# Shared network of a gated mixture kernel: groups of 512 tokens, one tile for the last 64 gate and up columns, h2 turned once, logits between the first tiles

## The chip, the core and the metric

The kernel runs on one core of a Trainium2 chip. The time is that of the device for one launch, in microseconds, as the median of several runs. Five engines work beside each other, each through its own queue in order: TensorE (PE: matrix products into the eight PSUM banks), VectorE (DVE), ScalarE (ACT), GpSimd (POOL) and SyncE (SP), which here only issues transfers. Semaphores order work between them.

## The reference

`x` is 2048 tokens of 512 numbers. Two gated residual blocks follow each other (D = H = 512):

```python
x = x + tanh(g_xattn) * xattn(layernorm(x), token_ids, ctx, ctx, ctx)  # one of 4 experts by token id
x = x + tanh(g_ffn)   * ffn(layernorm(x), gate_weight, Wg, Wu, Wd, Sg, Su, Sd)

def ffn(x):                                   # T = 2048 here
    scores = softmax(x @ gate_weight.T)       # 64 experts
    # best score of each of 8 groups; the 3 best groups stay; of their experts the 6 best
    topk_w, topk_i = top_k(masked scores, 6)
    # every (token, choice) gets its rank within its expert; slots past 191 all fall on slot 191
    out_e = (silu(rows @ Wg[e].T) * (rows @ Wu[e].T)) @ Wd[e].T      # 352 inner columns, 64 experts
    y = sum over the 6 choices of topk_w * out_e[slot]
    shared = (silu(x @ Sg.T) * (x @ Su.T)) @ Sd.T                    # 704 inner columns
    return y + shared
```

All is float32. The change lies in `shared`, in the logits, and in how the lists of the routed rows are made.

## The kernel before, in words

A float32 product is made of three products of rounded parts (`F32R`): each operand is split into hi (rounded by ACT) and lo (the rest, subtracted by VectorE), and TensorE adds hi*hi, hi*lo and lo*hi.

*Stage A* (to about 163 us) does the first block in 19 tiles of tokens, and scatters x1 and its normalised rows h2 to DRAM (`x1_rows`).

*Logits.* SP loads h2 again in four blocks of 512 tokens (L381, L383), the first in four pieces of 128 columns. TensorE turns them (`turnB`, L1454), ACT copies them (`hTf`, L630), TensorE multiplies them with the gate weights in plain float32 (`logit`, L1462) and turns the result back (`turn_logits`, L1470). VectorE copies both (L1021, L1024). The copies of h2 are then overwritten.

*Stage B* is the shared network, in eight groups of 256 tokens (`stepB`). For each group SP loads x1 and h2 once more (`b2_load`), TensorE turns h2 again (`turn_group`, L1482) and ACT and VectorE split it (`hiB`, `loB`). The 704 inner columns are six tiles, four of 128 and two of 96 (`MST`). For each tile TensorE makes gate and up, 24 matmuls of 256 columns (`gate_up`, L1356 to L1358), into two halves of one bank, and ACT and VectorE go through Silu (L649), product (L1210), hi (L653), lo (L1212) in turn. Tile m + 2 waits for the product of tile m. Then come the down products, 18 matmuls of 512 columns for each 128 tokens (`down`, L1503), and the residual on VectorE (`residB`, L1201).

*Routing* has no stage of its own. VectorE does it in small steps written out by hand between the tiles of stage B (`gaps`): group_best to prefixes in group 0, up to slot_number in group 1, to slot_parts in group 2, and in groups 3 to 5 the one-hots. TensorE adds `count` and `ranks` in group 1, `turn_over` after group 2 and one `list_tile` (L1544, six matmuls) for each 128 tokens. In group 1 `count` stands after tile 3, the copy of its result on VectorE after tile 4, and `ranks` after tile 5. One token tile's one-hots are 12 instructions of 128 columns (L1153, L1154), in a ring of four.

*Stage C* goes through the 64 experts. In step e TensorE does gate/up tile 0 of expert e, turns the rows of expert e + 1 (`turn_x`, L1558), does the down product of e - 1 (L1626, L1629) and tiles 1 and 2 of e (L1608, L1610). ACT and VectorE split the next weights meanwhile, and the turned rows in two instructions each (`hi_x`, `lo_x`, L1247). POOL gathers rows (L544) and adds results to `out` (L553). Weights come by SP, 2.1 MB an expert.

`keep_warm` (L1365) are matmuls without use that fill waits known in advance.

## Time and profile before

| | us |
|---|---|
| median of 3 runs | 1171.23 (1169.86 to 1171.71) |
| the profiled execution | 1171.25 |
| its span, first to last instruction | 1169.3 |
| TensorE busy in the span | 1107.2 (95%) |
| VectorE / ACT / POOL busy | 943.7 / 727.6 / 467.3 |
| from 0 to 156 | stage A, the second block's rows to 163 |
| from 166.1 to 199.3 | turning h2 and the logits |
| from 199.3 to 430 | stage B |
| from 430 to about 1130 | stage C |
| the rest | last slots, copies, last stores |

Spans of stages are read from the lines that TensorE runs. In the rows below "L1503" is line 1503 of the kernel. A busy time on TensorE is the union of its matmuls; each record includes the time in which the array fills and empties, so the mean of one (0.39 us for 512 columns) is longer than the distance between two.

### The profile page before, as it was taken

To read this page: it belongs to the slowest core of one execution; us is meant where nothing else is said; L and a number is where in the kernel's file an instruction comes from. 1 tells how busy PE (TensorE), PEld (TensorE's weight loads), DVE (VectorE), ACT (ScalarE), POOL (GpSimd) and SP (SyncE) were. 2 spreads that over 40 slices of the span, in tenths; PEclk is the share of its full clock that TensorE was granted. 3 is DMA by queue.
4 is the path that set the end of the run, shared out by engine and by line. 5 is a ranking of instruction groups with operands and counts; after the bars stand their busy time and mean duration, and the time that the engine had idled before them with its cause. 6 is when DMAs were issued, how large, how long until landed. Compare 5 with 4: busy or idle time off the path is not lost.

```text
span 1169.3 us, 24640 instructions
## 1 busy us (share of the span) xinstructions
PE 1107.2 (95%) x7124; PEld 1005.4 (86%) x7125; DVE 943.7 (81%) x2263; ACT 727.6 (62%) x1499; POOL 467.3 (40%) x362
## 2 busy tenths in 40 slices
PE   4999979999999999999999999999999999999982
PEld 4788865998888999999999999999999999999971
DVE  7687762766665359999999999999999999999961
ACT  3222243222111248888888888888888888888851
POOL 4455310000000104555555555655655654655533
PEclk9999989999999999999999999999999999999996
DMA  4463242022233538989889888999988989989838
GB/s 175 136 197 127 82 153 103 21 88 97 71 123 121 185 102 277 275 274 268 277 273 268 279 272 265 277 274 265 283 274 266 284 271 266 283 272 267 227 49 144
DMA packets 67159, 239.97 MB, mean 205 GB/s; under 512 B 10031, under 2 KB 12207, under 8 KB 58222
## 3 DMA queue, kind: packets, MB, share of 16 engines
q1 hardware_dynamic: 38158, 169.50, 42.3%
q0 software_dynamic: 28960, 69.96, 24.9%
q8 instruction: 22, 0.36, 0.1%
q14 instruction: 19, 0.16, 0.1%
HBM read 193.21 MB, written 48.36 MB: 207 GB/s over the span
## 4 chain that ended last, share of the span: by engine, by line
PE 85%; DVE 4%; DMA 2%; ACT 1%; issue 1%; POOL 1%; SPq 0%; ACTq 0%; POOLq 0%; DVEq 0%
PE PS L1608 24%; PE PS L1610 12%; PE PS L1626 11%; PE PS L1629 7%; PE PS L1503 6%; PE PS L1356 5%; PE PS L1358 5%; PE PS L1357 5%; PE PS L1558 4%; PE PS L1462 1%; DVE hot L1154 1%; DVE hot L1153 1%; DMA rows<-x_rows 1%; PE PS L1454 1%; PE PS L1482 1%
## 5 line engine op out<-in xcount | busy, mean ns | idle before, releaser
L1608 PE MATMUL PS<-xT,parts 128*128 128x384 f32 (+1 forms) x1536 | 431.1, 352 | 1.0 <-DVE guC L1264 1.0
L1610 PE MATMUL PS<-xT,parts 128*128 128x192 f32 (+1 forms) x1536 | 385.9, 251 | 0.0
L553 POOL DMA_INDIRECT out<-ot,tokc x128 | 224.9, 1757 | 277.7 <-ACT ot L731 216.4
L1608 PEld LDWEIGHTS PS<-xT,parts 128*128 128x128 f32 (+1 forms) x1536 | 274.6, 179 | 11.1 <-DVE guC L1264 1.3
L1610 PEld LDWEIGHTS PS<-xT,parts 128*128 128x128 f32 (+1 forms) x1536 | 278.4, 181 | 2.8
L1236 DVE TENSOR_TENSOR parts<-raw,parts 128x704 fp32r<-128x704 f32 x256 | 226.3, 885 | 4.9 <-ACT parts L684 0.4
L544 POOL DMA_INDIRECT xg<-token_rows,gtok x128 | 160.5, 1254 | 140.2 <-DVE gtok L1180 51.4
L684 ACT ACTIVATE parts<-raw 128x704 fp32r<-128x704 f32 x256 | 199.0, 779 | 0.0
L1626 PE MATMUL PS<-parts,actC 128*128 128x512 f32 (+1 forms) x576 | 169.4, 402 | 0.3 <-DVE actC L1277 0.3
L1242 DVE TENSOR_TENSOR parts<-raw,parts 128x512 fp32r<-128x512 f32 (+1 forms) x192 | 130.1, 678 | 0.1
L1626 PEld LDWEIGHTS PS<-parts,actC 128*128 128x128 f32 (+1 forms) x576 | 103.5, 189 | 19.7 <-DVE actC L1277 1.1
L695 ACT ACTIVATE parts<-raw 128x512 fp32r<-128x512 f32 (+1 forms) x192 | 120.2, 627 | 0.0
L1629 PE MATMUL PS<-parts,actC 128*128 128x512 f32 (+1 forms) x384 | 119.3, 392 | 0.0
L710 ACT ACTIVATE xlC<-PS 128x384 f32<-128x384 f32 (+1 forms) x192 | 92.8, 483 | 41.9 <-PE PS L1610 41.8
L1264 DVE TENSOR_TENSOR guC<-PS,xlC 128x384 f32<-128x384 f32 (+1 forms) x192 | 106.1, 553 | 14.2 <-ACT xlC L710 12.1
L1356 PE MATMUL PS<-hTg,parts 128*128 128x256 f32 (+1 forms) x384 | 109.7, 286 | 0.4 <-DVE acB L1210 0.4
L1357 PE MATMUL PS<-hTg,parts 128*128 128x256 f32 (+1 forms) x384 | 108.3, 282 | 0.0
L1358 PE MATMUL PS<-hTg,parts 128*128 128x256 f32 (+1 forms) x384 | 108.2, 282 | 0.0
L649 ACT ACTIVATE suB<-PS 128x256 f32<-128x256 f32 (+1 forms) x48 | 18.3, 382 | 129.3 <-PE PS L1358 129.2
L717 ACT ACTIVATE suC<-guC 128x192 f32<-128x192 f32 (+1 forms) x192 | 69.3, 361 | 31.3 <-DVE guC L1264 31.2
L1629 PEld LDWEIGHTS PS<-parts,actC 128*128 128x128 f32 (+1 forms) x384 | 72.1, 188 | 16.2
L723 ACT ACTIVATE actC<-acC 128x192 fp32r<-128x192 f32 (+1 forms) x192 | 69.2, 360 | 25.4 <-DVE acC L1271 19.3
(221 smaller groups left out, 1840.9 us busy)
## 6 DMA issues: line engine op xcount, KB each, us to landing
raw<-wgu SPq DMA_DIRECT2D x64, 1408.0 KB, 6.1
raw<-wdA SPq DMA_DIRECT2D x64, 512.0 KB, 4.8
raw<-wdB SPq DMA_DIRECT2D x64, 192.0 KB, 6.1
xrow<-x_rows SPq DMA_DIRECT2D x8, 1024.0 KB, 5.8
token_rows<-rows SPq DMA_DIRECT2D x4, 1152.0 KB, 10.8
raw<-ctxT SPq DMA_DIRECT2D x4, 1024.0 KB, 9.9
out<-xrow SPq DMA_DIRECT2D x8, 512.0 KB, 2.8
out<-fb POOLq DMA_DIRECT2D x8, 512.0 KB, 11.9
```

What stands on the lines that cost most here:

```text
L544: pool.indirect_dma_start(xg[0:n, par, c, :], None, token_rows, bass.IndirectOffsetOnAxis(ap=gtok[0:n, e, c:c + 1], axis=0), bounds_check= ...
L553: pool.indirect_dma_start(out, bass.IndirectOffsetOnAxis(ap=tokc[0:n, e, c:c + 1], axis=0), ot[0:n, par, c, :], None, bounds_check=T - 1, ...
L684: nc.scalar.activation(w_part(par, 0, lo, n, r), raw[0:r, par * WE + lo:par * WE + lo + n], ACT.Copy).then_inc(s_wghi, 1)
L1236: v.tensor_tensor(w_part(par, 1, lo, n, r), raw[0:r, par * WE + lo:par * WE + lo + n], w_part(par, 0, lo, n, r).bitcast(F32), ALU.subtract ...
L1242: v.tensor_tensor(w_part(par, 1, lo, n, r), raw[0:r, par * WE + lo:par * WE + lo + n], w_part(par, 0, lo, n, r).bitcast(F32), ALU.subtract ...
L1356: mm(dst, ah, bh, start=(n == 0), stop=False)
L1357: mm(dst, ah, bl, start=False, stop=False)
L1358: last = mm(dst, al, bh, start=False, stop=(n == len(terms) - 1))
L1608: mm(PS[0:r, b0 + u, 0:2 * CAP], w_part(par, 0, lo, r), xT[:, par, k, :, :].rearrange("p t n -> p (t n)"), start=(k == 0), stop=False)
L1610: last = mm(PS[0:r, b0 + u, 0:CAP], w_part(par, 1, lo, r), xT[:, par, k, 0, :], start=False, stop=(k == KH - 1))
L1626: first = mm(PS[:, 4, :], actC[0:r, par, m, pa * 2 * CA:pa * 2 * CA + CA], w[pb], start=(m == 0 and pa == pb), stop=(m == 2 and pa == 1))
L1629: rest = mm(PS[:, 5, :], actC[0:r, par, m, CA:2 * CA], w[pb], start=(m == 0 and pb == 0), stop=(m == 2 and pb == 1))
```

## The change

- `GROUP` goes from 2 to 4 tiles of 128 tokens; there are four groups of 512. Gate and up fill a whole bank each (banks 2 and 3, 4 and 5 in turn).
- The 704 columns are five tiles of 128 and one tile in which the last 64 gate columns and the last 64 up columns stand together. The product of that tile has hi on partitions 0 to 63 and lo on 64 to 127 of `act5`, and the last down rows are stored on both halves.
- h2 is turned once and kept (`hTf`, all tokens). The parts of a group are taken from it in SBUF. SP copies h2 in DRAM to `token_rows`, and stores only the 64 weights of each token beside it.
- Logits of block c stand between the first gate/up tiles of group 0, as does part of the splitting of the shared weights.
- The down products use banks 6 and 7 in turn, so the third and the fourth of a group wait for the residual of the first and the second. Before each residual stand routing steps (`gaps[6 + q]`).
- The one-hots of a token tile are two comparisons of 768 columns on VectorE with f16 slot numbers, and a multiplication by the token number on ACT (`hot_ids`). All are in group 2. The exponential stands in group 1.
- `turned_x`: one instruction on ACT and one on VectorE split the turned rows of an expert.

The core of the diff:

```diff
-MST = [P] * 4 + [96] * 2
-MSO = [P * min(i, 4) + 96 * max(i - 4, 0) for i in range(6)]
+MSR = MS - 5 * P
+UP0 = MS + MSR
...
-GROUP = 2
+GROUP = 4
...
+        turned_x = PS[:, 0:2, 0:2 * XW].rearrange("p b (k n) -> p b k n", k=2)[:, :, :, 0:CAP]
+
+        def turn_bank(n):
+            return (0, 1, 4, 5)[n % 4] if n < 2 * GROUP else n % 2
+
+        def gate_bank(m):
+            return 2 + 2 * (m % 2)
+
+        def hot_tiles(step):
+            n = (0, 2, 4, 6, 8, 10, 11, 13, 14, 15, NTOK)
+            return range(n[step], n[step + 1])
...
+                sp.dma_start(hrow[0][:, q, :], x1_tiled[:, q, H:2 * H]).then_inc(s_h0[q], 16)
+            sp.dma_start(hrow[1][:, :, :], x1_tiled[:, 4:8, H:2 * H]).then_inc(s_hl[1], 16)
+            sp.wait_ge(s_shlo, KH)
+            for c in (2, 3):
+                sp.dma_start(hrow[c][:, :, :], x1_tiled[:, 4 * c:4 * c + 4, H:2 * H]).then_inc(s_hl[c], 16)
+            sp.dma_start(token_rows[:, 0:H], x1_rows[:, H:2 * H]).then_inc(s_rows, 16)
+
+            def x1_load(g, q):
+                if g > 0:
+                    sp.wait_ge(s_st[q], 16 * g)
+                sp.dma_start(xrow[:, q, :], x1_tiled[:, GROUP * g + q, 0:H]).then_inc(s_xr[q], 16)
+
+            def out_store(g, q):
+                sp.wait_ge(s_res, GROUP * g + q + 1)
+                sp.dma_start(out_tiled[:, GROUP * g + q, :], xrow[:, q, :]).then_inc(s_st[q], 16)
+
...
+            sp.wait_ge(s_lgb, 4)
+            for q in range(GROUP):
+                x1_load(0, q)
...
+            sp.wait_ge(s_roww, 1)
+            sp.dma_start(token_rows.rearrange("(i p) w -> p i w", p=P)[:, :, H:RW], z3[:, :, 0:E]).then_inc(s_rows, 16)
+            for q in range(GROUP):
+                out_store(1, q)
+                x1_load(2, q)
+            sp.wait_ge(s_rows, 32)
+            sp.wait_ge(s_over, 1)
+            load_gu(0, 0)
+            load_d(0, 0)
+            sp.wait_ge(s_ovTc, 4)
+            sp.dma_start(over_wT[E:2 * E, :, :], over_wT[0:E, :, :]).then_inc(s_twice, 16)
+            for q in range(GROUP):
+                out_store(2, q)
+                x1_load(3, q)
+            sp.wait_ge(s_gt, 1)
+            load_gu(1, 1)
+            load_d(1, 1)
...
+            def hot_ids(i):
+                act.wait_ge(s_hoteq, i + 1)
+                nc.scalar.activation(hot[:, i % RING, 1, :, :], hot[:, i % RING, 1, :, :], ACT.Copy,
+                                     scale=tok_id[:, i:i + 1]).then_inc(s_hot, 1)
+
+            for n_ in range(KH):
+                sh_hi(n_)
+            act.wait_ge(s_x1s[1], 16 * (NT // 2))
+            keep_h(0)
+            hiB(0)
+            keep_h(1)
+            for n_ in range(KH, KH + 6):
+                sh_hi(n_)
+            for g in range(NGRP):
+                for m in range(6):
+                    gated(g, m)
+                    if g == 0 and m < 2:
+                        keep_h(m + 2)
+                    hi_actB(g, m)
+                    if g == 1 and m == 0:
+                        act.wait_ge(s_d, 1)
+                        nc.scalar.activation(z1[:, :, 0:E], z0[:, :, 0:E], ACT.Exp).then_inc(s_exp, 1)
+                    if g == 2:
+                        if m < 4:
+                            over_copy(m)
+                        for i in hot_tiles(m):
+                            hot_ids(i)
+                if g + 1 < NGRP:
+                    hiB(g + 1)
+                if g == 2:
+                    for q in range(GROUP):
+                        for i in hot_tiles(6 + q):
+                            hot_ids(i)
...
+                lanes = lane_no[:, :].unsqueeze(1).broadcast_to([P, TOPK, P])
+                v.tensor_tensor(hot[:, i % RING, 0, :, :], lanes,
+                                slot_lo_f[:, i, 0:TOPK].unsqueeze(2).broadcast_to([P, TOPK, P]), ALU.is_equal)
+                v.tensor_tensor(hot[:, i % RING, 1, :, :], lanes,
+                                slot_hi_f[:, i, 0:TOPK].unsqueeze(2).broadcast_to([P, TOPK, P]), ALU.is_equal).then_inc(s_hoteq, 1)
...
+            def stepB(g, gaps):
+                for m in range(6):
+                    productB(g, m)
+                    lo_actB(g, m)
+                    for step in gaps[m]:
+                        step()
+                if g + 1 < NGRP:
+                    loB(g + 1)
                 for q in range(GROUP):
...
+                    if g + 1 < NGRP:
+                        for step in gaps[6 + q]:
+                            step()
+                        residB(g, q)
+
+            for n_ in range(KH):
+                sh_lo(n_)
+            loB(0)
+            keep_lgT(0)
+            for n_ in range(KH, KH + 6):
+                sh_lo(n_)
+            stepB(0, [[lambda: keep_lgT(1), lambda: keep_logits(0)], [lambda: keep_lgT(2), lambda: keep_logits(1)],
+                      [lambda: keep_lgT(3), lambda: keep_logits(2)], [lambda: keep_logits(3), largest],
+                      [shifted, floored], [group_best],
+                      [best_groups, mark_groups], [in_groups, lambda: best_experts(early), lambda: best_experts(late)],
+                      [lambda: mark_experts(early), lambda: mark_experts(late)], [chosen]])
+            stepB(1, [[lambda: prefixes(0), lambda: prefixes(1)], [lambda: prefixes(2), lambda: prefixes(3)],
+                      [exp_sum, probabilities], [counts], [within, is_last], [last_past],
+                      [last_chosen, slot_number, kept], [kept_slots, lambda: token_slots(early), lambda: token_slots(late)],
+                      [kept_weights, row_weights, past, past_weights], [slot_ids, slot_parts]])
+            stepB(2, [[lambda m=m: hots(m)] for m in range(10)])
+            stepB(3, [[], [slot_lists], [], [], [], []])
...
+                        lo = k * 2 * MS + m * P + u * UP0
+                        wh, wl = sh_part(0, lo, P), sh_part(1, lo, P)
+                        dst = PS[:, gate_bank(m) + u, :]
+                        mm(dst, wh, hx[:, 0, k, :], start=(k == 0), stop=False)
+                        mm(dst, wh, hx[:, 1, k, :], start=False, stop=False)
+                        last = mm(dst, wl, hx[:, 0, k, :], start=False, stop=(k == KH - 1))
...
+            def downs(g, between):
+                (w0, r0), (w1, r1), (w2, r2), (w3, r3) = [down(g, q) for q in range(GROUP)]
                 pe.wait_ge(s_blo, 6 * g + 5)
...
+                if g > 0:
+                    pe.wait_ge(s_res, GROUP * g - 1)
+                else:
+                    pe.wait_ge(s_shlo, KH + 6)
+                    pe.wait_ge(s_lgc, 4)
+                w0()
+                if g > 0:
                     pe.wait_ge(s_res, GROUP * g)
...
+                w1()
                 pe.wait_ge(s_blo, 6 * g + 6)
...
+                r0()
+                between(0)
+                r1()
+                between(1)
+                pe.wait_ge(s_res, GROUP * g + 1)
+                w2()
+                r2()
+                between(2)
+                pe.wait_ge(s_res, GROUP * g + 2)
+                w3()
+                r3()
+                between(3)
 
...
             turnB(0)
+            logit(0)
+            turnB(1)
+            gate_up(0, 0)
+            turnB(2)
+            logit(1)
+            turn_logits(0)
+            gate_up(0, 1)
+            turnB(3)
+            logit(2)
+            turn_logits(1)
+            gate_up(0, 2)
+            logit(3)
+            turn_logits(2)
+            gate_up(0, 3)
             turn_logits(3)
+            gate_up(0, 4)
+            gate_up(0, 5)
+            downs(0, nothing)
+
+            gate_up(1, 0)
+            gate_up(1, 1)
+            gate_up(1, 2)
+            count()
+            gate_up(1, 3)
+            ranks()
+            gate_up(1, 4)
+            gate_up(1, 5)
+            downs(1, nothing)
+
+            for m in range(6):
+                gate_up(2, m)
+                if m < 4:
+                    turn_over(m)
+                lists(m - 1)
+            downs(2, lambda q: lists(5 + q))
+
+            gate_up(3, 0)
+            lists(9)
+            for m in range(1, 6):
+                gate_up(3, m)
+            turn_x(0, 0)
+            downs(3, nothing)
```

## Rows read from the trace of the kernel before

**Rows 1.** Chain that ended last, shares of the span by engine.

```profile
PE 85%; DVE 4%; DMA 2%; ACT 1%; issue 1%; POOL 1%; SPq 0%; ACTq 0%; POOLq 0%; DVEq 0%
```

**Rows 2.** Windows A:B, us, busy PE, PEld, DVE, ACT, POOL (each with its count), PEclk, DMA, GB/s.

```profile
376.00:402.00 26.00, 26.00 (x188) 24.62 (x187) 8.78 (x21) 5.78 (x14) 4.01 (x4) 1.00 0.59 199
...
600.00:900.00 300.00, 300.00 (x1956) 279.78 (x1956) 284.66 (x632) 260.73 (x549) 167.31 (x111) 1.00 0.90 274
```

**Rows 3.** Chain in order of time: start, us, what; last shared groups, an expert.

```profile
394.70 0.87 PE PS L1482 x8
395.58 8.23 PE PS L1503 x36
...
420.99 0.78 PE PS L1558 x8
421.77 8.27 PE PS L1503 x36
...
451.96 0.79 PE PS L1558 x8
```

**Rows 4.** Timeline of TensorE, first turns and logits: start, us, what.

```profile
166.14 0.63 PE L1454 MATMUL PS<-ident,rows 128*128 128x128 f32 x4 [1.09 <-DMA rows<-x_rows]
...
174.55 3.66 PE L1454 MATMUL PS<-ident,rows 128*128 128x128 f32 x16 [3.11 <-DMA rows<-x_rows]
178.14 3.65 PE L1462 MATMUL PS<-hTf,gate_w 128*64 128x512 f32 x8
181.72 1.97 PE L1454 MATMUL PS<-ident,rows 128*128 128x128 f32 x16
```

**Rows 5.** Groups by line and shape, 199.3 to 435: busy us, mean ns, idle before, releaser.

```profile
L1201 DVE SCALAR_TENSOR_TENSOR xrow<-PS,tg,xrow 128x512 f32<-128x512 f32 x16 | 11.4, 749 | 22.3 <-PE PS L1503 22.3
...
L1544 PE MATMUL PS<-hot 128*128 128x128 f16 x96 | 8.1, 221 | 7.7 <-DVE hot L1154 7.4
...
L1129 DVE TENSOR_TENSOR z<-z,z 128x1024 f32<-128x1024 f32 x1 | 1.2, 1220 | 0.0
```

**Rows 6.** Page, costliest groups, two roundings on ACT.

```profile
L684 ACT ACTIVATE parts<-raw 128x704 fp32r<-128x704 f32 x256 | 199.0, 779 | 0.0
...
L695 ACT ACTIVATE parts<-raw 128x512 fp32r<-128x512 f32 (+1 forms) x192 | 120.2, 627 | 0.0
```

**Rows 7.** Timeline of ACT, a Silu of 512 columns, a table load.

```profile
148.46 0.60 ACT L599 ACTIVATE suA<-PS 128x512 f32<-128x512 f32 x1 [2.16 <-PE PS L1358]
...
203.44 1.28 ACT L649 ACT_TABLE_LOAD   x1
```

**Rows 8.** Timeline of VectorE: product, routing steps, one-hots, turned rows.

```profile
149.09 0.69 DVE L924 TENSOR_TENSOR acA<-PS,suA 128x512 f32<-128x512 f32 x1 [0.27 <-ACT suA L599]
...
208.98 1.27 DVE L1066 MAX8 g<-g 128x8 f32<-128x13 f32 x16
...
211.53 0.09 DVE L1069 MATCH_VALUE_LOAD g13r<-g,g 128x8 f32 x1
...
213.72 0.15 DVE L1069 MATCH_REPLACE8 g13r<-g,g 128x13 f32<-128x13 f32 x1
...
218.18 1.12 DVE L1080 MAX8 key<-z 128x8 f32<-128x66 f32 x8
...
287.37 0.25 DVE L1153 TENSOR_SCALAR hot<-lane_no,slot_lo_f 128x128 f16<-128x128 f16 x1
...
289.46 0.30 DVE L1154 TENSOR_SCALAR hot<-lane_no,slot_hi_f,tok_id 128x128 f16<-128x128 f16 x1
...
445.45 1.02 DVE L1247 TENSOR_TENSOR xT<-PS,xT 128x384 fp32r<-128x384 f32 x2
```

**Rows 9.** Groups by line and shape on VectorE, stage A.

```profile
L856 DVE TENSOR_TENSOR at_row<-row_no,place 128x2048 bf16<-128x2048 f32 x1 | 2.3, 2283 | 0.0
```

**Rows 10.** Busy time by window, granted clock after waits.

```profile
177.00:178.00 1.00, 1.00 (x6) 0.82 (x4) 0.00 (x0) 0.75 (x2) 0.00 (x0) 0.50 1.06 399
...
1136.00:1138.00 2.00, 0.00 (x0) 0.00 (x0) 0.46 (x1) 0.63 (x1) 0.02 (x1) 1.00 0.58 70
```

More of the change, by code:

```diff
@@ L657, in over_copy, with hi_actB @@
+            def hi_actB(g, m):
+                n, r = 6 * g + m, P if m < 5 else MSR
+                act.wait_ge(s_acB, n + 1)
+                if g > 0 and m == 0:
+                    act.wait_ge(s_dn, GROUP * g)
+                dst = actB[:, 0, m, :] if m < 5 else act5[0:MSR, :]
+                nc.scalar.activation(dst, acB[0:r, n % 2, :], ACT.Copy).then_inc(s_bhi, 1)
             def over_copy(c):
@@ L1180, in slot_lists @@
                 v.tensor_scalar(gtok[:, :, :], listed[:, :, :], float(T - 1), None, ALU.min).then_inc(s_gt, 1)
-            def nothing():
-                pass
-            before_b2 = [largest, shifted, floored]
-            gaps = [[group_best, best_groups, mark_groups, in_groups, lambda: best_experts(early),
-                     lambda: best_experts(late), lambda: mark_experts(early), lambda: mark_experts(late),
-                     chosen, lambda: prefixes(0), lambda: prefixes(1)],
-                    [lambda: prefixes(2), lambda: prefixes(3), exp_sum, probabilities, counts, nothing,
-                     within, is_last, last_past, last_chosen, slot_number],
-                    [kept, kept_slots, lambda: token_slots(early), lambda: token_slots(late), kept_weights,
-                     row_weights, past, past_weights, slot_ids, slot_parts],
-                    [lambda i=i: one_hots(i) for i in range(6)],
-                    [lambda i=i: one_hots(i) for i in range(6, 12)],
-                    [lambda i=i: one_hots(i) for i in range(12, NTOK)],
-                    [slot_lists]]
@@ L1223, in _, with hots, residB @@
-            for step in before_b2:
-                step()
-            for g in range(NGRP - 1):
-                stepB(g, g % 2, True, gaps[g])
-            stepB(NGRP - 1, 1, False)
+            def hots(step):
+                for i in hot_tiles(step):
+                    one_hots(i)
+            def residB(g, q):
+                dve.wait_ge(s_dn, GROUP * g + q + 1)
+                dve.wait_ge(s_xr[q], 16 * (g + 1))
+                v.scalar_tensor_tensor(xrow[:, q, :], PS[:, 6 + q % 2, :], tg[:, 1:2], xrow[:, q, :],
+                                       ALU.mult, ALU.add).then_inc(s_res, 1)
@@ L1323, in _ @@
             lo_gu(1, 1, 1)
+            residB(NGRP - 1, 2)
+            residB(NGRP - 1, 3)
             dve.wait_ge(s_xz, 1)
@@ L1495, in gate_up, with down, whole, rest @@
                 last.then_inc(s_gu, 1)
-            def down(g, gp):
-                def part(q, ms):
-                    for m in ms:
-                        r = MST[m]
+            def down(g, q):
+                def whole():
+                    for m in range(5):
                         lo = SGU + m * H
                         for pa, pb in ((0, 0), (0, 1), (1, 0)):
-                            last = mm(PS[:, 4 + q, :], actB[0:r, pa, m, q * P:(q + 1) * P], sh_part(pb, lo, H, r),
-                                      start=(m == 0 and pa == pb), stop=(m == 5 and pa == 1))
-                    return last
-                pe.wait_ge(s_blo, 6 * g + 5)
-                if not isinstance(g, int) or g > 0:
+                            mm(PS[:, 6 + q % 2, :], actB[:, pa, m, q * P:(q + 1) * P], sh_part(pb, lo, H),
+                               start=(m == 0 and pa == pb), stop=False)
+                def rest():
+                    for pb in range(2):
+                        last = mm(PS[:, 6 + q % 2, :], act5[:, q * P:(q + 1) * P], sh_part(pb, SGU + 5 * H, H),
+                                  start=False, stop=(pb == 1))
+                    last.then_inc(s_dn, 1)
+                return whole, rest
```

408 lines of the change are left out of this document (149 added, 259 removed).

## The prediction

> **What bounds the kernel now.** Read first the chain of waits: 85% of what ended last is TensorE [rows 1], so the question is where TensorE works and where it waits. The stage windows answer it. In the expert stage it is busy for 300.00 of 300.00 us while the DMA engines are at 0.90, and the last shared groups are as full, 26.00 of 26.00 us [rows 2]. The change touches the stretch from the first turn of h2 (166.14 [rows 4]) to the end of the last shared down product (421.77 + 8.27 = 430.04 [rows 3]), 263.9 us. In it TensorE waits for the one-hots of the routing (7.4 us, the idle part of the slot-list row [rows 5]) and for the first rows of h2 (3.11 us before 174.55, in a stretch at the 1.2 GHz level: 16 turns take 3.66 us there, 1.97 us later [rows 4]).
>
> The profiled execution took 1171.25 us with a span of 1169.3; the median is 1171.23, so no correction is needed.
>
> **Unit prices on TensorE.** A down product of 36 matmuls of 512 columns takes 8.23 us in the chain, 0.229 each. The six gate and up tiles of a group of 256 tokens lie between its end (403.81) and 420.99: 17.2 us for 144 matmuls, 0.119 each. So a doubled width saves only 0.238 - 0.229 = 0.009 us a pair. The turns of a group cost 0.87 us, eight times [rows 3].
>
> **Work removed.**
> - Gate and up: 8 x 144 matmuls of 256 columns (137.4 us) become 4 x (5 x 24 + 12) = 528 of 512 columns (120.9). -16.5 us, of which 48 pairs fewer (the 64 + 64 columns in one tile) are 11 and the width 5.
> - Down: 288 become 16 x 17 = 272: 65.9 to 62.3, -3.6 us. The last tile has hi and lo of the product on 64 partitions each, against the weight rows stored twice, so two matmuls do.
> - Turning h2 a second time: 8 x 0.87 goes, -7.0 us.
>
> Sum -27.1 us. What stays as work: 64 turns of h2 at 0.123 (7.9), 16 of the past weights (2.0), the logits 4 x 3.58 (14.3 [rows 4]), their turns (2.0 at most), counts and ranks (5 matmuls, 1.2), 16 slot-list tiles (8.1 [rows 5]), the turn of the first expert's rows (0.8). With 120.9 and 62.3 the new stage has 219.5 us of work. The old one had 246.6, so 263.9 - 246.6 = 17.3 us of it were waits or low clock.
>
> **Waits of the new order.** I walk the queues with these prices. On 512 columns: Silu 0.60 [rows 7], product 0.69 [rows 8], ACT's rounding 0.63 [rows 6], subtraction about 0.68 (as the product). So a tile's lower part is ready 2.7 us after its matmuls end. A residual is 0.75, a full pass over the 16 x 64 scores 1.22 [rows 5], 16 small MAX8 1.27, 16 small replacements 213.72 - 211.53 + 0.15 = 2.35, 8 wide MAX8 1.12 [rows 8]. A gate/up tile pair takes 24 x 0.229 = 5.5 us.
> - *Start.* Each 128 rows of h2 now come in one load with four times longer runs; before, the first part landed at 166.1 [rows 4], and I take the same. Four tiles, turned as they land, and ACT's copy (0.6) bring the first logits to about 169.5: 1.4 us above the work. The clock had fallen here before and came back about 3.5 us after steady work began (half clock still at 177 to 178 [rows 10]); I charge half of 3.5, 1.8 us. Bounds 0 and 5. The load waits before 174.55 and their slow turns go, since splitting and logits stand in that place; next late is the load of the second four tiles, one megabyte, which logits 0 cover.
> - *turnB(2), turnB(3)* stand behind a gate/up tile and use two banks; ACT copies them only after that tile's Silu. The third turn waits about 0.5: 1.0 us in both.
> - *Down of group 0.* Two tiles and their rests are issued in 34 x 0.229 = 7.8 us; the third needs residB(0, 0), which VectorE reaches behind: shifted and floored of tile 4 (1.2 + 0.8), product and lower part of tile 5 (to +3.9 us after tile 5 ended on TensorE), group_best 1.2, loB(1) 4 x 0.62, best_groups 1.3, mark_groups 2.35, its own 0.75: +12.1. TensorE waits 4.3 us. Behind it nothing but the third and fourth tile, and behind these group 1. An idle time of 2.0 of 2.0 us left the clock at full [rows 10], the longer and repeated idle before 174.55 did not; I take that 4.3 us trips it and costs 3.5 / 2 = 1.75. Together 6.0. The fourth tile's wait is then covered.
> - *Ranks.* ranks() now stands right after gate_up(1, 3), but counts() on VectorE comes after the lower part of that very tile: 2.7 + 0.2 + hand-over = 3.0 us with everything of TensorE queued behind. Before, counts had a whole tile more. Lower bound 2.9, upper 4.7 with the clock.
> - *Down of group 1*, in the same way: within and is_last 2.4, tile 5 to +4.4, last_past 1.2, loB 2.5, three passes 3.7, residual 0.75: +12.6, a wait of 4.8, with the clock 6.5.
> - *Exp* is moved between Silus of group 1: two table loads of 1.28 [rows 7] and some 1.07 us fit in the 5.5 us of a tile. Nothing is charged; if not, the counts come later by what is over.
> - *Group 2, the one-hots.* Now 12 instructions of 128 columns a token tile take 289.46 - 287.37 + 0.30 = 2.4 us [rows 8]. New are two of 768 elements. The nearest row is the broadcast comparison of 2048 elements, 2.28 us, 1.1 ns an element [rows 9]: 0.9 us each, 1.8 a tile. ACT gets one multiplication, 0.78 for 704 elements [rows 6], so 0.85 to 0.93. A step of two token tiles then goes in a ring: Silu to lower part 2.7, two tiles 3.6, the last multiplication 0.9 = 7.2 us, where TensorE has 5.5 + 0.5 (over turns) + 1.0 (lists) = 7.0. While tile 5 is short (2.75), lists(4) waits for tile 9: about 4 us; lists(6), after loB(3) and two more tiles on VectorE, waits about 2. With the half microseconds of tiles 1 to 3: 7.9 us. Bounds 2 (one-hots at 0.5 each) and 11 (at today's 2.4 a tile).
> - *Down of group 3*: its first residual now stands before lo_gu(1, 1, 0); 0.4 us.
>
> Sum of waits 1.4 + 1.8 + 1.0 + 6.0 + 3.0 + 6.5 + 7.9 + 0.4 = 28.0. Stage 219.5 + 28.0 = 247.5, against 263.9: -16.4 us. 27.1 of work go, 10.7 of waits come.
>
> On the one-hots the Trainium skill has a rule that decides what my row leaves open, for at_row reads 4-byte values: in Vector Engine (DVE) Microarchitecture Reference, section 5.1, two results a cycle need every 2-byte operand at a step of one, and one element read again and again as a source of a two-source operation ran at one result a cycle. Here each slot number is read 128 times. By that rule the sum stands; without it the first rival holds.
>
> On the table load, ScalarE: Activation LUTs, section "What ACT_TABLE_LOAD costs", has a drain of 1.38 us on top of each; the row shows 1.28 us alone. By the page the stretch would be 6.4 us and counts about 2 later. No part of the sum uses it.
>
> **Costed at nothing.** The expert stage: ACT's and VectorE's two instructions on the turned rows become one. TensorE has no idle time there [rows 2], so nothing is gained. x is ready about 0.45 us later, because the second subtraction no longer starts under the first copy; it is ready at 446.5 (445.45 + 1.02 [rows 8]), and the next expert's first matmul is at about 451.96 - 2.9 = 449.1 [rows 3], a slack of 2.6. The DRAM copy of h2 into token_rows (4 MB) stands on SP behind the loads of h2 and before x1 of group 0, which is not wanted until some 60 us later. The weights of expert 0 wait on SP for roww of group 1, two groups ahead of their use; those of expert 1 for the row indices, some 15 us ahead. Freeing of banks 6 and 7 before tile 1 of expert 0 is one residual under its 2.9 us first tile.
>
> **Rivals.**
> A. *One-hots at two results a cycle.* For: the numbers are made f16. Against: the rule above. Then a tile is 1.0 us, the ring of group 2 falls to 5.6, below TensorE, and 6 to 7 us of its wait go: 1148 us.
> B. *Every wait trips the clock, and the routing steps run late.* For: three further waits of 2 to 4 us (ranks, lists(4), lists(6)), and half clock seen after broken work. Against: 2 us of full idle at full clock [rows 10]. 3 x 1.75 and some 2 us of semaphores at hand-overs: 1162 us.
> C. *Slower: merged eviction on the path of every expert.* If the slack of 2.6 us were gone (DMA or VectorE later than now), each of 63 steps would pay up to 0.45, 28 us: 1155 + 28 = 1183. It decides once x is ready within 0.45 us of the need. The trace shows six times that.
> D. *The change moves the bound only.* VectorE holds back every group so that the 27 us of work come back as waits: 1171. It needs 16 us more of waits than the walk finds, twice the whole of group 2.
>
> **How the numbers follow.** Forecast 0.69, A 0.10, B 0.13, C 0.04, D 0.04. Time 1171.25 - 16.4 = 1154.9, say 1155. The forecast's own spread is +-5; A and most of B are taken in: 1147 to 1163. Within 0.2% (2.3 us, what this kernel's timing can tell from nothing) is half of D, 0.02, and a rest; slower is C, half of D and something for the unknown: 0.07; faster 0.90.
>
> **What would show it.** After: 528 gate/up matmuls and 272 of down at 0.229; the expert stage beginning near 414; in the waits of TensorE, residuals before the third tile of down 0 and 1 at 4 to 5 us, the copy of the counts before ranks at 3, ACT's multiplied one-hots about 6 in total; one-hot comparisons at 0.9 us; an expert period unchanged at 10.9 us. Wrong would be: comparisons near 0.5 us (A), granted clock 0.5 after ranks (B), TensorE idle in expert steps (C).

## The result, and the profile after

The changed kernel takes 1161.33 us (median of 4 runs, 1160.04 to 1163.5) against 1171.29 us before on the same chip: ratio 0.9923, interval 0.991 to 0.9935, a gain of 10.0 us by the medians. The forecast was 1155 with 1147 to 1163. The direction and the range held, the range by 1.7 us; the gain is 0.61 of the 16.4 us worked out. The profiled execution took 1161.94 us, 9.3 less than before; its span is 1160.2, 9.1 less.

The page's first part and its chain after. What ended last is TensorE for 84% and VectorE for 7%, where it was 85% and 4% [rows 1]: work went and waits for VectorE came.

```profile
span 1160.2 us, 22615 instructions
## 1 busy us (share of the span) xinstructions
PE 1088.3 (94%) x6419; PEld 960.9 (83%) x6421; DVE 927.5 (80%) x1991; ACT 729.3 (63%) x1403; POOL 471.1 (41%) x362
...
PE 84%; DVE 7%; issue 2%; ACT 2%; DMA 1%; POOL 1%; SPq 0%; POOLq 0%; DVEq 0%; ACTq 0%
```

TensorE's waits from the load ahead of the first turn of h2 to the first expert (line, what it waited for: us in total, times, longest). Here `xrow` is the residual, `hot` the one-hots, `cm` the copied counts, `hrow` the loads of h2:

```profile
PE PS L1535 <- DVE xrow L1215: 9.2, 3, 4.6
PE PS L1597 <- ACT hot L673: 8.5, 8, 2.4
PE PS L1582 <- DVE cm L1132: 3.2, 1, 3.2
PE PS L1492 <- DMA hrow<-x_rows: 2.9, 3, 1.5
PE PS L1500 <- ACT hTf L641: 0.7, 1, 0.7
PE PS L1492 <- ACT hTf L641: 0.6, 2, 0.3
```

These are the waits of the walk (the prediction's way through the queues): residuals before the third tile of down 0 and 1 (4.16 and 4.61 us), the counts before ranks, one-hots 8.5 in all. What the walk did not have is in the windows, where PEclk is the column behind the five engines (0.50 is 1.2 GHz, called half clock below; 1.00 is 2.4):

```profile
240.00:242.00 2.00, 2.00 (x6) 1.53 (x5) 1.93 (x15) 0.00 (x0) 0.00 (x0) 0.50 0.20 49
...
274.00:276.00 2.00, 2.00 (x6) 1.56 (x5) 0.00 (x0) 0.00 (x0) 0.00 (x0) 0.50 0.00 0
...
298.00:300.00 2.00, 2.00 (x6) 1.62 (x5) 1.93 (x16) 0.00 (x0) 0.00 (x0) 0.50 0.00 0
...
359.00:365.00 6.00, 5.05 (x17) 4.10 (x18) 4.84 (x6) 2.77 (x3) 0.00 (x0) 0.50 0.38 130
...
600.00:900.00 300.00, 300.00 (x1956) 279.80 (x1955) 284.42 (x605) 259.12 (x522) 169.09 (x111) 1.00 0.91 274
```

Half clock follows the two residual waits, as charged, but also the ranks (274 to 276) and the one-hots in down 2 (359 to 365). The last row is the expert stage, as full as before [rows 2].

### The profile page after: what moved, and what is told of

It is laid out like the page before. It is cut to its first block, busy times and chain, and to the rows that moved or that the text cites. A ratio compares the mean times of both kernels' runs of the same rounds, so it can differ in the third digit from the quotient of the medians.

```text
span 1160.2 us, 22615 instructions
## 1 busy us (share of the span) xinstructions
PE 1088.3 (94%) x6419; PEld 960.9 (83%) x6421; DVE 927.5 (80%) x1991; ACT 729.3 (63%) x1403; POOL 471.1 (41%) x362
## 4 chain that ended last, share of the span: by engine, by line
PE 84%; DVE 7%; issue 2%; ACT 2%; DMA 1%; POOL 1%; SPq 0%; POOLq 0%; DVEq 0%; ACTq 0%
PE PS L1684 24%; PE PS L1686 12%; PE PS L1700 11%; PE PS L1703 7%; PE PS L1616 4%; PE PS L1535 3%; PE PS L1391 3%; PE PS L1393 3%; PE PS L1392 3%; PE PS L1524 3%; PE PS L1525 3%; PE PS L1526 3%; PE PS L1500 1%; DVE hot L1179 1%; DVE hot L1181 1%
## 5 line engine op out<-in xcount | busy, mean ns | idle before, releaser
L557 POOL DMA_INDIRECT xg<-token_rows,gtok x128 | 164.8, 1287 | 105.6 <-issue 46.5
L746 ACT ACTIVATE suC<-guC 128x192 f32<-128x192 f32 (+1 forms) x192 | 69.4, 361 | 27.7 <-DVE guC L1298 27.6
L656 ACT ACTIVATE suB<-PS 128x512 f32<-128x512 f32 (+1 forms) x24 | 14.2, 593 | 113.4 <-PE PS L1526 111.9
L1224 DVE TENSOR_TENSOR acB<-PS,suB 128x512 f32<-128x512 f32 (+1 forms) x24 | 16.6, 692 | 69.7 <-ACT suB L656 69.6
L1535 PE MATMUL PS<-parts,actB 128*128 128x512 f32 x240 | 63.0, 421 | 9.4 <-DVE xrow L1215 9.2
```

The lines of the kernel that those rows point to most:

```text
L557: pool.indirect_dma_start(xg[0:n, par, c, :], None, token_rows, bass.IndirectOffsetOnAxis(ap=gtok[0:n, e, c:c + 1], axis=0), bounds_check= ...
L1535: mm(PS[:, 6 + q % 2, :], actB[:, pa, m, q * P:(q + 1) * P], sh_part(pb, lo, H), start=(m == 0 and pa == pb), stop=False)
```

## Where the 16.4 us went: the walk against the trace

Starts of TensorE's steps in the profiled executions. The stage goes from the first turn of h2 (165.34) to the first expert matmul (418.84): 253.5 us, where before it was 263.9 by the chain (263.7 by these starts) and the walk has 247.5.

| stretch of TensorE, us | walk: work + waits | after | difference |
|---|---|---|---|
| first turn to first gate/up tile | 7.5 + 3.2 = 10.7 | 12.7 | +2.0 |
| gate/up of group 0, logits 1 to 3 | 46.8 + 1.0 = 47.8 | 48.3 | +0.5 |
| down 0 | 15.6 + 6.0 = 21.6 | 21.6 | 0 |
| gate/up of group 1, with ranks | 31.4 + 3.0 = 34.4 | 36.0 | +1.6 |
| down 1 | 15.6 + 6.5 = 22.1 | 22.1 | 0 |
| groups 2 and 3 with the lists | 102.6 + 8.3 = 110.9 | 112.8 | +1.9 |
| sum | 219.5 + 28.0 = 247.5 | 253.5 | +6.0 |

Of the last stretch, down 2 alone takes 24.0 us (347.35 to 371.37), with half clock in it. The rest of the profiled difference lies outside the stage: the stage starts 0.8 earlier, and from its end to the end of the span there are 741.4 us after and 739.3 before (+2.1). The expert stage itself, from its first matmul to the issue of the last additions into `out` in the chain, is 692.4 us before and 692.6 after; the 2 us lie behind it, in the last copies and stores. There the chain goes through VectorE's copy `fb` after and through ACT's before, and the first three stores take 1.17, 1.20 and 0.73 us after, 0.39 to 0.44 before.

## The experiments

All are edits of the changed kernel. Ratios are to the kernel before, whose runs share the chip; "gain" is against the changed kernel's 1161.33. Its runs do not stand beside those of the edits; the kernel before had medians of 1170.5 to 1171.3 beside the four sets of runs, so a gain can be off by about 1 us. A step's length is read from one profiled execution, and a second one of the changed kernel has the same to 0.1 us, but for the start (11.9 us to the first gate/up tile, for 12.7).

**Ranks one tile later.** Is it the place of ranks, and is its price the wait alone?

```diff
             gate_up(1, 3)
-            ranks()
             gate_up(1, 4)
+            ranks()
             gate_up(1, 5)
```

> The changed kernel (1161.3 us) with ranks() one gate/up tile later, after gate_up(1, 4). My account: TensorE loses 3.2 us there waiting for the copied counts and then works 3.4 us at 1.2 GHz, worth 1.7. Both should go and the granted clock stay at 1.00 around it: 4.9 us, 1156.4 us. Rival (the wait only moves: VectorE's within and is_last now wait for the ranks and hold tile 5 and the down products): 1161, with a new wait of about 3 us further on. Rival (only the idle time counts, the clock does not): 1158.1.

Measured: 1152.43 us, ratio 0.9835 (0.9816 to 0.9853), a gain of 8.9, where 4.9 were expected. The wait is gone from the list, and gate/up of group 1 takes 31.0 us in place of 36.0: the 5.0 of wait and clock. The rest is not of this wait: down 1 takes 21.2 (-0.9) and down 2 21.5 (-2.5). In down 2 half clock did not go away, it came earlier: from 342.8 to 346.3, in the first matmuls of down 2 behind waits of 1.97 and 1.23 us for one-hots, and not behind the later wait. That later wait then fell from 2.44 to 0.84 us, so the slow matmuls were hidden in it. Windows of this kernel, ranks first, then down 2:

```profile
277.00:280.00 3.00, 3.00 (x15) 2.44 (x13) 2.07 (x3) 0.83 (x2) 0.00 (x0) 1.00 0.00 0
...
343.00:346.00 3.00, 3.00 (x9) 2.32 (x8) 2.27 (x4) 0.63 (x1) 0.00 (x0) 0.50 0.00 0
...
350.00:366.00 16.00, 13.93 (x82) 10.79 (x81) 12.28 (x16) 4.68 (x5) 1.05 (x1) 1.00 0.26 89
```

The same list tile in down 2, first in the changed kernel, then here:

```profile
358.21 0.56 PE L1597 MATMUL PS<-hot 128*128 128x128 f16 x6 [2.44 <-ACT hot L673]
```

```profile
353.45 0.51 PE L1597 MATMUL PS<-hot 128*128 128x128 f16 x6 [0.84 <-ACT hot L673]
```

**The residual ahead of the routing steps**, in groups 0 and 1.

```diff
+                        if g < 2:
+                            residB(g, q)
                         for step in gaps[6 + q]:
                             step()
-                        residB(g, q)
+                        if not (g < 2):
+                            residB(g, q)
```

> The changed kernel with the residual of each 128 tokens ahead of the routing steps in groups 0 and 1, where it stands behind them now. My account: the waits of 4.2 and 4.6 us before the third down product come from the steps that VectorE does first, and each brings 3.4 us at 1.2 GHz (1.7). Residuals are then ready about 0.7 us after they are wanted. Gain 4.2 + 4.6 + 3.4 - 1.4 = 10.8 us: 1150.5 us, clock 1.00 from 226 to 306 us apart from the ranks. Rival (VectorE is the bound of these groups, so the steps put off hold the next group's tiles): under 4 us gained, 1158 or more, with TensorE waiting for products of tiles 0 and 1 instead.

Measured: 1148.67 us, 0.9811 (0.9795 to 0.9828), a gain of 12.7, where 10.8 were expected. Down 0 falls from 21.6 to 17.0, down 1 from 22.1 to 17.25, 9.5 together. The rest lies elsewhere: there is no half clock after ranks (1.6), and that of down 2 came earlier (335.2 to 342.1 in this trace). Down 2 takes 21.2 for 24.0, while gate/up of group 2 takes 0.9 more. VectorE's timeline of the changed kernel shows what stood in the way (start, us; L1039 is loB, L1092 to L1095 the choice of the groups; 16 replacements are cut to one):

```profile
231.59 2.50 DVE L1039 TENSOR_TENSOR hx<-hTf,hx 128x512 fp32r<-128x512 f32 x4
234.00 1.26 DVE L1092 MAX8 g<-g 128x8 f32<-128x13 f32 x16
...
235.38 0.16 DVE L1095 MATCH_REPLACE8 g13r<-g,g 128x13 f32<-128x13 f32 x1
```

and TensorE's, waiting for it (the bracket is the idle time before and its releaser):

```profile
238.49 5.29 PE L1535 MATMUL PS<-parts,actB 128*128 128x512 f32 x15 [4.16 <-DVE xrow L1215]
```

The routing steps are needed by nothing for many microseconds; the residual is needed by a full bank. In this kernel the same wait before ranks, 3.22 us, was followed by full clock:

```profile
268.90 0.38 PE L1585 MATMUL PS<-pre,ones 128*128 128x512 bf16 x1 [3.22 <-DVE cm L1132]
```

```profile
269.40:271.40 2.00, 2.00 (x10) 1.63 (x9) 0.00 (x0) 0.00 (x0) 0.00 (x0) 1.00 0.00 0
```

In the changed kernel 3.22 us is followed by half clock:

```profile
273.21 0.63 PE L1582 MATMUL PS<-pre,ones 128*128 128x512 bf16 x1 [3.22 <-DVE cm L1132]
```

A second execution of the changed kernel has the same 3.22 us, before 272.60, and matmuls at 0.63 us in place of 0.39 behind it up to 276. So the length of a wait by itself did not decide.

**The waits filled.** What is the clock's part of the price?

```diff
                 between(1)
+                if g < 2:
+                    keep_warm(2, 18)
                 pe.wait_ge(s_res, GROUP * g + 1)
...
+                        if i in (8, 9):
+                            pe.wait_ge(s_res, 2 * GROUP)
+                            keep_warm(6, {8: 8, 9: 4}[i])
+                        if i in (11, 12):
+                            keep_warm(2, {11: 10, 12: 4}[i])
                         list_tile(i)
...
             gate_up(1, 3)
+            pe.wait_ge(s_res, GROUP)
+            keep_warm(7, 13)
             ranks()
```

> The changed kernel with matmuls of no use put into the waits (18 before the third down product of groups 0 and 1, 13 before ranks, 8, 4, 10 and 4 before the late slot-list tiles of group 2; 0.23 us each), all data and waits as they are. It separates the idle time from the low clock behind it. My account: the four stretches at 1.2 GHz (3.4, 3.4, 3.4 and 6.9 us) come from the idle time before them; filled, the clock stays at 1.00 from 200 us on and 1.7 x 3 + 2.7 = 7.8 us go: 1153.5 us. Rival (the slow stretches are hidden by waits that follow, or have another cause): 1160 to 1162.

Measured: 1156.58 us, 0.9869 (0.9849 to 0.9888), a gain of 4.75. The clock stood at 1.00 for the whole stage behind the start:

```profile
178.00:415.00 237.00, 231.36 (x1165) 183.84 (x1165) 131.71 (x294) 69.56 (x108) 5.04 (x5) 1.00 0.25 83
```

against 0.96 in the changed kernel:

```profile
178.00:418.80 240.80, 219.07 (x999) 169.80 (x999) 130.99 (x293) 68.57 (x107) 5.04 (x5) 0.96 0.25 81
```

From the first gate/up tile to the first expert it takes 234.8 us, not 240.8: low clock costs 6.0 us in this order. By step it is 1.6 after ranks, 1.2 in down 1, 2.5 in down 2, but only 0.65 in down 0, where the walk charged 1.75. In down 0 half clock slowed TensorE while the next residual was still being made, and at full clock the fourth tile waits 0.62 us for it instead. Down 0 and 1 make most of what these 6.0 lack to the 7.8 expected; the 4.75 in the time are less again, and in this profile the start, which is not filled, took 2 us longer.

**Half the width.** 512 columns as two matmuls of 256.

```diff
-                    for k in range(KH):
...
+                    for c in range(2):
+                        cut = slice(c * 2 * P, (c + 1) * 2 * P)
+                        for k in range(KH):
...
+                            mm(dst, wh, hx[:, 0, k, cut], start=(k == 0), stop=False)
+                            mm(dst, wh, hx[:, 1, k, cut], start=False, stop=False)
+                            last = mm(dst, wl, hx[:, 0, k, cut], start=False, stop=(k == KH - 1))
```

> The changed kernel with every gate/up matmul of 512 columns cut into two of 256, the same weights loaded for both, everything else as it is. It prices the width alone. My account, 0.119 against 0.229 us: 528 x 0.009 = 5 us more work, of which group 2, which waits for slot lists anyway, hides about 1: 1165.3 us. Rival (the width is worth most of the gain, because weight loads no longer fit under a matmul): 1170 or more. Rival (worth nothing): 1161.

Measured: 1162.97 us (6 runs, 1160.95 to 1167.47), 0.9941 (0.992 to 0.9961): 1.6 us more, with an interval that overlaps the changed kernel's, so the time alone shows nothing; the steps do. Gate/up of group 3, which waits for nothing, goes from 30.49 to 32.15, 1.66 us; group 0 takes 1.3 more, group 1 1.5 (against the filled kernel, which has no low clock there either), and group 2 0.3, where the one-hots are waited for. With 1.66 for each group it would be 6.6 us (an estimate from group 3), over the 5 of the forecast; 4.8 are seen in the steps. Back came 1.6, because half clock after ranks did not come here (1.00, again behind 3.22 us), and 0.9 in down 2. So the time shows little of what the width is worth, and 1.6 us of that is hidden by the clock, not by the waits.

**One-hots of the lists one step later.** ACT's last pass and TensorE's list stand one step further behind.

```diff
-                        for i in hot_tiles(m):
-                            hot_ids(i)
+                        if m > 0:
+                            for i in hot_tiles(m - 1):
+                                hot_ids(i)
...
-                lists(m - 1)
-            downs(2, lambda q: lists(5 + q))
+                lists(m - 2)
+            downs(2, lambda q: lists(4 + q))
 
             gate_up(3, 0)
+            lists(8)
+            gate_up(3, 1)
             lists(9)
...
```

> The changed kernel (1161.3 us) with the slot lists one step later: ACT multiplies the one-hots of a step after the next tile's Silu and rounding, TensorE lists them two gate/up tiles behind instead of one. My account: the 8.5 us that TensorE waits for one-hots in group 2 come from a ring (Silu, product, rounding, subtraction, two comparisons, multiplication) and not from VectorE's or ACT's total work, so about 7 us go, and the low clock that followed lists(6) in one execution (up to 2.7) does not appear: 1153 us. Rival (VectorE's work for a step, 1.4 + 3.8 us, and the residuals are the bound of group 2): under 3 us gained, 1158.5 or more, with TensorE waiting for products instead.

Measured: 1155.22 us, 0.9865 (0.9848 to 0.9882), a gain of 6.1. All 8.5 us of waits for one-hots are gone, and gate/up of group 2 takes 34.8, not 41.3. In down 2, which stays at 24.1, a wait of 3.79 us for the residual comes in their place (the list has four residual waits of 13.0 us in all, for three of 9.2), since one-hots stand before it on VectorE; the clock is at half behind it (356 to 363).

**One-hots as they were.** Twelve instructions again and no pass of ACT.

```diff
-        slot_hi_f = h_("slot_hi_f", [P, NTOK, 8], F16)
-        slot_lo_f = h_("slot_lo_f", [P, NTOK, 8], F16)
+        slot_hi_f = h_("slot_hi_f", [P, NTOK, 8], F32)
+        slot_lo_f = h_("slot_lo_f", [P, NTOK, 8], F32)
...
+                for k in range(TOPK):
+                    v.tensor_scalar(hot[:, i % RING, 0, k, :], lane_no[:, :], slot_lo_f[:, i, k:k + 1], None, ALU.is_equal)
+                    last = v.tensor_scalar(hot[:, i % RING, 1, k, :], lane_no[:, :], slot_hi_f[:, i, k:k + 1],
+                                           tok_id[:, i:i + 1], ALU.is_equal, ALU.mult)
```

> The changed kernel with the one-hots made as before: 12 instructions of 128 columns on VectorE, slot numbers in float32, no multiplication on ACT; the rest as changed. It prices that part alone. My account: VectorE 2.35 us a tile instead of 1.9, but ACT's 0.94 us goes from the end of each ring; two tiles 4.7 against 3.8 + 0.94, so the ring and the waits for slot lists stay (8 to 9 us), 1161.5 us. Rival (the wider comparisons are what made room for all 16 tiles in one group): 1166 or more.

Measured: 1158.19 us, 0.9889 (0.987 to 0.9907), a gain of 3.1. In the page's terms VectorE pays 54.6 us for the sixteen tiles (24.4 + 30.2) where the new form pays 30.4 and ACT 15.0; yet TensorE waits 4.4 us for them, not 8.5:

```profile
L1178 DVE TENSOR_SCALAR hot<-lane_no,slot_hi_f,tok_id 128x128 f16<-128x128 f16 x96 | 30.2, 322 | 0.0
L1177 DVE TENSOR_SCALAR hot<-lane_no,slot_lo_f 128x128 f16<-128x128 f16 x96 | 24.4, 255 | 0.0
```

So the new one-hots cost about 3 us of the change's gain in this place, with less work on VectorE (the two intervals lie just apart). Not all of it is the one-hots' own. Gate/up of group 2 and down 2 take 61.5 us here and 65.4 in the changed kernel, but 62.8 with ranks later or with the waits filled, where the same one-hots are made as in the changed kernel and down 2 loses nothing to the clock. That leaves 1.3 us. My reading is that their way is longer, since ACT's pass stands behind the roundings of a tile; only the time is shown. The walk's upper bound, 11 us of waits at 2.4 us a tile, was wrong for the old form.

**The comparisons with both operands at a step of one.** This is the price of the first rival.

```diff
+                row_pair = slot_lo_f[:, :, :].rearrange("p i k -> p (i k)")
...
-                                slot_lo_f[:, i, 0:TOPK].unsqueeze(2).broadcast_to([P, TOPK, P]), ALU.is_equal)
+                                row_pair[:, 0:P].unsqueeze(1).broadcast_to([P, TOPK, P]), ALU.is_equal)
...
```

> The changed kernel with the second operand of both one-hot comparisons read as a row of 128 f16 numbers at a step of one, again for each of the six, in place of one number read 128 times. It leaves the right slot lists out, so rows are gathered for and added to wrong tokens or none; only the stage up to the first expert is read. It tests the forecast's first rival and the rule that I set against it. By the rule (a step of one in every 2-byte operand gives two results a cycle) a comparison falls from 0.95 to about 0.55 us, and the waits for slot lists from 8.5 us to 3 or less. If the comparison is bound otherwise, it stays at 0.95.

The second comparison is changed in the same way; the kernel leaves the right slot lists out. Measured in one run: 1150.17 us. The same instruction, shapes and types take 552 ns in place of 950 (first this kernel, then the changed one with ACT's pass):

```profile
L1180 DVE TENSOR_TENSOR hot<-lane_no,slot_lo_f 128x768 f16<-128x768 f16 x16 | 8.8, 552 | 0.0
```

```profile
L1181 DVE TENSOR_TENSOR hot<-lane_no,slot_hi_f 128x768 f16<-128x768 f16 x16 | 15.2, 951 | 0.0
L1179 DVE TENSOR_TENSOR hot<-lane_no,slot_lo_f 128x768 f16<-128x768 f16 x16 | 15.2, 950 | 0.0
L673 ACT ACTIVATE hot<-hot,tok_id 128x768 f16<-128x768 f16 x16 | 15.0, 935 | 28.4 <-DVE hot L1181 28.4
```

The list waits fall to 2.9 us, and from the first gate/up tile to the first expert it is 232.5 us, 8.3 less. Behind that the slot lists are others, so the rest of the time says nothing. The first rival would have been worth 8 us in this kernel. Of that 2.5 are the low clock in down 2, which does not come here: gate/up of group 2 and down 2 take 56.6 us, 6.3 less than the 62.8 with ranks later or with the waits filled, and this agrees with the 6 to 7 of the prediction.

**The three orders together**: ranks later, lists later, and the residual first in groups 0 to 2, the third as well because the wait for it had come up in down 2 with the later lists.

```diff
+                        if True:
+                            residB(g, q)
                         for step in gaps[6 + q]:
                             step()
-                        residB(g, q)
+                        if not (True):
+                            residB(g, q)
...
+            gate_up(1, 4)
             ranks()
-            gate_up(1, 4)
...
-                lists(m - 1)
-            downs(2, lambda q: lists(5 + q))
+                lists(m - 2)
+            downs(2, lambda q: lists(4 + q))
...
```

> The changed kernel with ranks one tile later, the residuals ahead of the routing steps in groups 0 to 2, and the slot lists one step later. My account: the three gains add, since each is idle time of TensorE at another place: 5 + 12 + 7 to 10 us, 1137 us, TensorE waiting under 4 us between the first gate/up tile and stage C. Rival (VectorE becomes the bound once these are gone): 1145 or more.

Measured: 1133.85 us (1131.79 to 1135.84), 0.9684 (0.9662 to 0.9706), a gain of 27.5; the single gains add up to 8.9 + 12.7 + 6.1 = 27.7. That they agree so well is partly luck: the low clock after ranks (1.6) and in down 2 (about 2) is counted in both of the first two, and the residual of group 2 put first is in none of them. By step, against the changed kernel: gate/up of group 1 -5.0, down 0 -4.7, down 1 -5.4, gate/up of group 2 -6.5, down 2 -5.6, group 3 +0.4. TensorE's waits up to the first expert, and its busy time behind the start:

```profile
PE PS L1496 <- DMA hrow<-x_rows: 2.6, 4, 1.0
PE PS L1539 <- DVE xrow L1216: 2.1, 6, 0.6
```

```profile
178.00:392.40 214.40, 211.52 (x1004) 164.81 (x1003) 130.75 (x293) 68.26 (x108) 5.06 (x5) 1.00 0.27 92
```

The first expert matmul is at 392.47, the stage 226.8 us: 7.3 above the 219.5 of work, so that the 27.1 us of removed work are seen in full, and 10.0 of the waits and low clock of before (17.3) on top.

**The start filled as well**, and two repeats.

```diff
+                        keep_warm(7, (4, 2, 2, 6)[q])
```

> e8_all with useless matmuls in the waits for the first rows of h2 (4, 2, 2 and 6 of 512 columns ahead of the first four tiles). Theory (the first logits run at 1.2 GHz because of these waits): the logits' 8 matmuls at 3.7 us instead of about 5.1, clock 1.00 from 170 on, and the useless matmuls themselves take little of the waits, so 1.5 to 2.5 us less than e8_all: 1132. Rival (the low clock comes from the stage before, where nothing is filled, or the fill delays the turns by as much as the clock gives): 1134 or more, logits at 5 us or the start to the first gate tile still at 12.7.

> e8_all once more, beside e9 on the same chip. Theory: 1134 again, and the time from the first expert matmul to the end within 739 to 741.5 us, as in all executions so far. Rival (its lead came partly from a lucky order of the last transfers): 1137 or more.

> The changed kernel once more, for the expert stage and the end. If the 2.1 us by which its stretch from the first expert matmul to the end was longer than before is chance between executions, it lies anywhere from 739 to 741.5 us; if the change made it longer, it is 741 again.

Measured: 1132.02 us (1130.61 to 1133.04), 0.9664 (0.9648 to 0.9681), and for the unfilled one 1133.55, 0.9683 (0.9665 to 0.9701). The intervals overlap, so the 1.5 us have the expected sign and are not shown. The traces show the clock's part: the first logits run at full clock. The whole start, from the first turn to the first gate/up tile, is 11.5 us filled and 12.8 and 11.8 in the two executions that are not, and so varies by as much as the filling gives. First the changed kernel, then the filled one (start, us):

```profile
171.29 5.08 PE L1500 MATMUL PS<-hTf,gate_w 128*64 128x512 f32 x8 [0.69 <-ACT hTf L641]
```

```profile
171.90 3.65 PE L1505 MATMUL PS<-hTf,gate_w 128*64 128x512 f32 x8 [0.69 <-ACT hTf L641]
```

The changed kernel, once more, took 1161.46 us with 741.5 from the first expert to the end of the span; the repeat of the three orders had 739.6, the filled one 740.0, both with the same expert stage of code. If the change made this stretch longer, 741 was expected again, and it came; but the kernels with all of the change and 739.6 speak against the change as such, and no edit of it has more than 740.4. From the first expert to the last issue there are 692.6 us in each of these, so the difference lies behind it; what decides between 47 and 49 us there is open.

## Why the prediction was right, and where its sizes were off

*Work removed.* Right. The 528 gate/up matmuls of 512 columns, 272 of down and the missing second turn are all there. The pace in gate/up of group 3 was 0.229 us, as taken (30.49 us for 132, with one list tile of 0.3 among them). The width was worth more than the 5 us of the sum: 1.3 to 1.7 a group. That all of it can be seen in the time is shown by the three orders together.

*Start: 3.2 us forecast.* The term was mis-sized by 2.0 (1.2 in the second execution), by the loads and not by the clock. Behind the first turn the others waited 1.95 us for them (the 2.9 of the list has 0.95 ahead of it), and the first logits began 6.0 us after the first turn, where 3.4 were taken (166.1 to 169.5). In the filled start, at full clock, it is 6.2. The clock's part in the logits was 5.08 - 3.65 = 1.4 for the 1.8 charged.

*Down 0 and 1: 6.0 and 6.5 us.* Waits 4.16 and 4.61 (forecast 4.3 and 4.8), each followed by half clock. With the residual first they are 4.7 and 4.8 us shorter. The stretches agreed to 0.1 us, and that is partly luck: the clock cost 0.65 and 1.2 us there, not 1.75 each, and waits of the fourth tile and the pace made up for it.

*Ranks: 3.0 us.* The wait was 3.22, but the sum put the clock behind it at nothing and kept it only for the upper bound. It came: 1.6 us more (filled), 5.0 in all (moved). This is the step of the walk that failed, and with it *group 2, the one-hots*: the waits, 8.5, were close to 7.9, but half clock after the late ones in down 2 (358.5 to 365.4), for which the sum had no term, took another 2.5 us. Both are what rival B said of the clock, but only two of its three places came (4.1 us for 5.25; there was none after lists(4)), and its 2 us of semaphores at hand-overs are not seen. So the mechanism lies on B's side, while the time, 1161.3 against its 1162, is that close by luck: the start (2.0) and the last copies and stores (2.1), which B does not have, fill the rest. And that the forecast's range held rests on its width; the sum missed 6.4 us.

*One-hots: 0.9 us each.* Measured 0.95, on ACT 0.935 (forecast 0.85 to 0.93). The Trainium skill (Vector Engine (DVE) Microarchitecture Reference, section 5.1) has one result a cycle where one element of a 2-byte source of a two-source operation is read again and again, two where every 2-byte operand has a step of one. The rows agree on both sides: 951 against 552 ns for the same 768 elements. The rule decided rival A rightly.

*Exp between Silus: nothing.* Right, ACT's timeline has both loads at 1.28 us and no gap (255.59 + 1.28 + 1.07 + 1.28 = 259.22, Silu at 259.26):

```profile
255.59 1.28 ACT L692 ACT_TABLE_LOAD   x1
256.88 1.07 ACT L692 ACTIVATE z<-z 128x1024 f32<-128x1024 f32 x1
257.97 1.28 ACT L656 ACT_TABLE_LOAD   x1
259.26 0.60 ACT L656 ACTIVATE suB<-PS 128x512 f32<-128x512 f32 x1
```

The Trainium skill (ScalarE: Activation LUTs, "What ACT_TABLE_LOAD costs") puts a drain of 1.38 us on top of each; no such time is in these rows.

*The expert stage: nothing.* Right: 300.00 of 300 us busy, 692.6 us for 692.4. TensorE never waits for the turned rows there (rival C); its one wait, 1.0 us for `guC`, is in the trace of before as well. Rival D needed 16 us more of waits; there were some 6 us more, clock included.

The last copies and stores took 2 us more than before; the prediction had no term for them, and nothing shows that this is the change's doing.

## What to carry to other kernels

When side work is written by hand into the gaps of an engine with its queue in order, what the bottleneck waits for goes first in each gap and the side work behind it: residuals put first, and two consumers on TensorE (ranks, lists) put one tile later, were worth 27.5 us here, nearly three times the change that they sat in. Halving the number of groups halved the places where side work can hide, so each place got twice as much, and what was hidden before (counts a tile later, residuals behind short steps) came out. And price a wait of TensorE by what the clock does after it, but only where the next step isn't waiting anyway: in the changed kernel half clock behind the list wait of down 2 cost 2.5 us, and ahead of that wait, in the kernel with ranks later, nothing.

## What the runs showed of the hardware

- Half clock did not follow from a wait's length alone. Behind 3.22 us before ranks it came in both executions of the changed kernel, and not with the residual first or with matmuls of 256 columns; behind 3.0 us it came in three other kernels (lists later, one-hots as they were, comparisons at a step of one). Behind the 4.2 and 4.6 us before down tiles it came each time.
- In the changed kernel each such stretch after ranks or in down 0 and 1 lasted about 3.5 us and cost 0.65 to 1.6 us in the time; the one in down 2, 6.9 us long, 2.5. In down 0 of four edits (ranks later, lists later, one-hots as they were, comparisons at a step of one) it lasted 6.9 us, and down 0 took 0.6 to 0.9 us more.
- Shorter waits close together were enough too: behind 1.97 and 1.23 us for one-hots, with a list tile between them, half clock came at 342.8 with ranks later; behind 2.01 and 1.23 us in the same place of the changed kernel it did not come.
- A wait removed elsewhere (ranks) moved a later stretch: from 358.5 to 365.4 in the changed kernel to 342.8 to 346.3.
- Useless matmuls in the waits kept the granted clock at 1.00 over 237 us.
